# Attention, quantized product and gate per chunk: the order of K and V swapped, the output projection put ahead of the quantized product

### What does this kernel compute?

```python
def reference(x, Wq, Wk, Wv, Wo, rhs):        # x [16, 2048, 1024], all weights [1024, 1024]
    xn = layernorm(x)
    q, k, v = (heads(xn @ W.T) for W in (Wq, Wk, Wv))     # 16 heads of 64
    # a query sees the 128 keys that end at its own position:
    # chunks of 128 queries against the chunk before and their own, under a band mask
    s = merge(softmax(mask(q @ k.T / 8)) @ v) @ Wo.T
    # int8 product: rows of xn and columns of rhs scaled to +-127 and rounded
    f = (int8(xn / sx) @ int8(rhs / sr)) * sx * sr
    return x + s * silu(f)
```

### What does the change do?

The V projection now stands where K stood and writes to p_proj; K follows after both halves of AV; the output projection stands before ffn and no longer waits for the copy-out of V. The DVE step after ffn (L351) and the copy-out of K are each cut in two halves of 512 columns, and the Q, K and ffn products that reuse p_proj wait for the first half before their first matmul, and for the second half before the second. On ACT the copy-out of V now follows the second exponential, then come quantization and the sum of squares, and only then the copy-out of K and the two copies that lay out Q (L412, L414). The order of the other DVE steps and of the DMA issues on SP is the same.

```diff
--- before.py
+++ after.py
@@ -349,8 +349,12 @@
                     if c >= 1:
                         W(vector, "a", ("silu", c - 1))
                     I(lambda c=c: vector.scalar_tensor_tensor(
-                        scr[:, GPRE:GPRE + 1024], p_proj[:, 0:1024],
-                        sm[:, LS[c % 2]:LS[c % 2] + 1], scr[:, RSB:RSB + 1024],
+                        scr[:, GPRE:GPRE + 512], p_proj[:, 0:512],
+                        sm[:, LS[c % 2]:LS[c % 2] + 1], scr[:, RSB:RSB + 512],
+                        ALU.mult, ALU.mult), "v", ("ffne0", c))
+                    I(lambda c=c: vector.scalar_tensor_tensor(
+                        scr[:, GPRE + 512:GPRE + 1024], p_proj[:, 512:1024],
+                        sm[:, LS[c % 2]:LS[c % 2] + 1], scr[:, RSB + 512:RSB + 1024],
                         ALU.mult, ALU.mult), "v", ("ffne", c))
                 if 0 <= i < nchunk:
                     c = i
@@ -405,15 +409,16 @@
                       "a", ("e1", c))
                 if 0 <= i + 1 < nchunk:
                     c = i + 1
-                    W(scalar, "t", ("k", c))
-                    I(lambda: scalar.copy(bfp[:, KROW:KROW + 1024], p_proj[:, 0:1024]),
-                      "a", ("kte", c))
-                    Wv(scalar, f"trq{c % 2}", 16 * (c // 2 + 1))
-                    I(lambda c=c: scalar.copy(bfp[0:64, QTM[c % 2]:QTM[c % 2] + 1024],
-                                              bfp[0:64, QTF:QTF + 1024]))
+                    W(scalar, "t", ("v", c))
                     I(lambda c=c: scalar.copy(
-                        bfp[64:128, QTM[c % 2] + 1024:QTM[c % 2] + 2048],
-                        bfp[64:128, QTF:QTF + 1024]), "a", ("qtm", c))
+                        bass.AP(bfp, VS[c % 3], [[BFP_COLS, 128], [65, 8], [1, 64]]),
+                        bass.AP(p_proj, 0, [[1024, 128], [64, 8], [1, 64]])),
+                      "a", ("vev0", c))
+                    I(lambda c=c: scalar.copy(
+                        bass.AP(bfp, VS[c % 3] + 8 * 65,
+                                [[BFP_COLS, 128], [65, 8], [1, 64]]),
+                        bass.AP(p_proj, 512, [[1024, 128], [64, 8], [1, 64]])),
+                      "a", ("vev", c))
                 if 0 <= i + 2 < nchunk:
                     c = i + 2
                     W(scalar, "v", ("qrd", c))
@@ -427,24 +432,27 @@
                     SWS(lambda c=c: scalar.activation(
                         bfp[:, QB[c % 2]:QB[c % 2] + 1024], q32[:], AF.Copy,
                         bias=-MAGIC), "a", ("qbf", c))
-                if 0 <= i + 1 < nchunk:
-                    c = i + 1
-                    W(scalar, "t", ("v", c))
-                    I(lambda c=c: scalar.copy(
-                        bass.AP(bfp, VS[c % 3], [[BFP_COLS, 128], [65, 8], [1, 64]]),
-                        bass.AP(p_av, 0, [[1024, 128], [64, 8], [1, 64]])),
-                      "a", ("vev0", c))
-                    I(lambda c=c: scalar.copy(
-                        bass.AP(bfp, VS[c % 3] + 8 * 65,
-                                [[BFP_COLS, 128], [65, 8], [1, 64]]),
-                        bass.AP(p_av, 512, [[1024, 128], [64, 8], [1, 64]])),
-                      "a", ("vev", c))
                 if 0 <= i + 2 < nchunk:
                     c = i + 2
                     I(lambda c=c: scalar.activation(
                         scr[:, CEN[(c + 1) % 2]:CEN[(c + 1) % 2] + 1024],
                         scr[:, CEN[c % 2]:CEN[c % 2] + 1024], AF.Square,
                         accum_out=sm[:, SQS[c % 2]:SQS[c % 2] + 1]), "a", ("sq", c))
+                if 0 <= i + 1 < nchunk:
+                    c = i + 1
+                    W(scalar, "t", ("k", c))
+                    I(lambda: scalar.copy(bfp[:, KROW:KROW + 512], p_proj[:, 0:512]),
+                      "a", ("kte0", c))
+                    I(lambda: scalar.copy(bfp[:, KROW + 512:KROW + 1024],
+                                          p_proj[:, 512:1024]), "a", ("kte", c))
+                if 0 <= i + 1 < nchunk:
+                    c = i + 1
+                    Wv(scalar, f"trq{c % 2}", 16 * (c // 2 + 1))
+                    I(lambda c=c: scalar.copy(bfp[0:64, QTM[c % 2]:QTM[c % 2] + 1024],
+                                              bfp[0:64, QTF:QTF + 1024]))
+                    I(lambda c=c: scalar.copy(
+                        bfp[64:128, QTM[c % 2] + 1024:QTM[c % 2] + 2048],
+                        bfp[64:128, QTF:QTF + 1024]), "a", ("qtm", c))
                 if 0 <= i + 1 < nchunk:
                     c = i + 1
                     W(scalar, "v", ("ffne", c))
@@ -472,13 +480,14 @@
                                             start=True, stop=True)) for t in range(8)],
                 "t", ("rsb", 0))
 
-            def PROJ(c, name, lhs_t, lhs_base, rhs_t, rhs_base, pout=None):
-                po = p_proj if pout is None else pout
+            def PROJ(c, name, lhs_t, lhs_base, rhs_t, rhs_base, half1_wait=None):
                 mms = []
                 for kc in range(8):
                     for half in range(2):
+                        if kc == 0 and half == 1 and half1_wait is not None:
+                            mms.append(half1_wait)
                         mms.append(lambda kc=kc, half=half: tensor.matmul(
-                            po[:, half * 512:(half + 1) * 512],
+                            p_proj[:, half * 512:(half + 1) * 512],
                             lhs_t[:, lhs_base + kc * 128:lhs_base + kc * 128 + 128],
                             rhs_t[:, rhs_base + kc * 1024 + half * 512:
                                   rhs_base + kc * 1024 + half * 512 + 512],
@@ -534,10 +543,12 @@
                     if c == 0:
                         Wv(tensor, "lwq", 128)
                     if i >= 0:
-                        W(tensor, "v", ("ffne", i))
+                        W(tensor, "v", ("ffne0", i))
+                        PROJ(c, "q", bfp, XNT[c % 2], wbf, 0 * 8192,
+                             half1_wait=lambda i=i: W(tensor, "v", ("ffne", i)))
                     else:
                         W(tensor, "v", ("rsbe", 0))
-                    PROJ(c, "q", bfp, XNT[c % 2], wbf, 0 * 8192)
+                        PROJ(c, "q", bfp, XNT[c % 2], wbf, 0 * 8192)
                 if 0 <= i < nchunk:
                     W(tensor, "a", ("e0", i))
                     SCORES(i, 1)
@@ -545,38 +556,26 @@
                     c = i + 1
                     W(tensor, "a", ("qte", c))
                     if c == 0:
-                        Wv(tensor, "lwk", 128)
-                    PROJ(c, "k", bfp, XNT[c % 2], wbf, 1 * 8192)
+                        Wv(tensor, "lwv", 128)
+                    PROJ(c, "v", bfp, XNT[c % 2], wbf, 2 * 8192)
                 if 0 <= i < nchunk:
                     c = i
                     W(tensor, "a", ("e1", c))
                     W(tensor, "v", ("e0m", c))
                     AVS(c, 0)
-                if 0 <= i + 1 < nchunk:
-                    c = i + 1
-                    if c >= 2:
-                        W(tensor, "v", ("comb", c - 2))
-                    if c == 0:
-                        W(tensor, "v", ("rsrow", 0))
-                        Wv(tensor, "lwv", 128)
-                    PROJ(c, "v", bfp, XNT[c % 2], wbf, 2 * 8192, pout=p_av)
-                if 0 <= i < nchunk:
-                    c = i
                     W(tensor, "v", ("e1m", c))
                     AVS(c, 1)
                 if 0 <= i + 1 < nchunk:
                     c = i + 1
-                    W(tensor, "a", ("kte", c))
-                    Wv(tensor, f"trql{c % 2}", 16 * (c // 2 + 1))
+                    W(tensor, "a", ("vev0", c))
                     if c == 0:
-                        Wv(tensor, "trs", 128)
-                    PROJ(c, "ffn", bfp, QLT[c % 2], qrhs, 0)
+                        Wv(tensor, "lwk", 128)
+                    PROJ(c, "k", bfp, XNT[c % 2], wbf, 1 * 8192,
+                         half1_wait=lambda c=c: W(tensor, "a", ("vev", c)))
                 if 0 <= i < nchunk:
                     c = i
                     Wv(tensor, f"trao{c % 2}", 16 * (c // 2 + 1))
-                    if c + 1 < nchunk:
-                        W(tensor, "a", ("vev", c + 1))
-                    else:
+                    if c >= 1:
                         W(tensor, "v", ("comb", c - 1))
                     if c == 0:
                         Wv(tensor, "lwo", 128)
@@ -590,6 +589,14 @@
                                     3 * 8192 + kc * 1024 + half * 512 + 512],
                                 start=(kc == 0), stop=(kc == 7)))
                     IMM(mms, "t", ("op", c))
+                if 0 <= i + 1 < nchunk:
+                    c = i + 1
+                    W(tensor, "a", ("kte0", c))
+                    Wv(tensor, f"trql{c % 2}", 16 * (c // 2 + 1))
+                    if c == 0:
+                        Wv(tensor, "trs", 128)
+                    PROJ(c, "ffn", bfp, QLT[c % 2], qrhs, 0,
```

(1 more changed line is left out.)

### What did one profiled run look like?

One profiled execution on the slowest core, in us unless ns is written; L12 is line 12 of the kernel. 1 busy time (PEld: TensorE's weight loads), 2 busy tenths in 40 slices (PEclk: granted clock), 3 DMA queues, 4 the chain that ended last, 5 costly groups with the idle time before them and its releaser, 6 DMA issues.

```text
span 914.4 us, 13201 instructions; the slowest of 8 cores (909.2 to 914.4 us)
## 1 busy us (share of the span) xinstructions
PE 669.7 (73%) x4625; PEld 344.0 (38%) x4625; DVE 519.8 (57%) x987; ACT 416.7 (46%) x417; POOL 17.7 (2%) x36
## 2 busy tenths in 40 slices
PE   0000268888888888888888888888888888888884
PEld 0000124444444444444444444444444444444442
DVE  4335414666666666666665556666666666566632
ACT  0000145555555555555555455555555555555540
POOL 7000000000000000000000000000000000000000
PEclk9999998999999999999999999999999999999995
DMA  8991723334444444344434344334444444353321
GB/s 159 187 190 47 161 44 67 94 91 99 104 104 105 105 104 104 97 100 93 91 83 104 93 105 99 93 93 98 104 104 105 104 104 105 95 102 81 81 38 56
DMA packets 193041, 91.28 MB, mean 100 GB/s; under 512 B 179272, under 2 KB 179656, under 8 KB 192976
## 3 DMA queue, kind: packets, MB, share of 16 engines
q1 hardware_dynamic: 188368, 82.04, 38.6%
q0 software_dynamic: 4608, 8.39, 5.9%
HBM read 37.98 MB, written 16.78 MB: 60 GB/s over the span
## 4 chain that ended last, share of the span: by engine, by line
PE 28%; ACT 26%; DMA 17%; DVE 15%; issue 10%; SPq 2%; DVEq 1%; ACTq 0%
PE p_proj L480 26%; DMA bfp<-bfp 11%; DMA scr<-rhst 6%; ACT q32t L424 4%; ACT bfp L427 4%; ACT bfp L396 4%; ACT scr L444 4%; ACT bfp L412 4%; ACT bfp L414 4%; DVE bfp L287 3%; ACT bfp L433 2%; DVE sm L281 2%; DVE sm L275 2%; DVE sm L278 2%; ACT bfp L437 2%
## 5 line engine op out<-in xcount | busy, mean ns | idle before, releaser
L480 PE MATMUL p_proj<-wbf,bfp 128*128 128x512 bf16 x1024 | 235.7, 384 | 80.6 <-DMA bfp<-bfp 54.0
L480 PEld LDWEIGHTS p_proj<-wbf,bfp 128*128 128x128 bf16 x1024 | 96.6, 98 | 199.7 <-issue 96.3
L586 PE MATMUL p_av<-wbf,bfp 128*128 128x512 bf16 x512 | 118.3, 385 | 60.4 <-DMA bfp<-bfp 60.4
L451 ACT ACTIVATE scr<-scr 128x1024 f32<-128x1024 f32 x32 | 33.8, 1057 | 186.2 <-DVE scr L351 186.2
L480 PE MATMUL p_av<-wbf,bfp 128*128 128x512 bf16 x512 | 115.8, 379 | 0.0
L480 PE MATMUL p_proj<-qrhs,bfp 128*128 128x512 bf16 x512 | 115.8, 379 | 0.0
L336 DVE RECIPROCAL sm<-p_sc 128x16 f32<-128x16 f32 x32 | 8.3, 258 | 157.2 <-PE p_sc L519 157.2
L586 PEld LDWEIGHTS p_av<-wbf,bfp 128*128 128x128 bf16 x512 | 48.4, 98 | 129.9 <-issue 78.5
L396 ACT CAST bfp<-p_proj 128x1024 bf16<-128x1024 f32 x32 | 32.4, 1012 | 117.4 <-PE p_proj L480 117.4
L424 ACT ACTIVATE q32t<-scr,sm 128x1024 int32<-128x1024 f32 x32 | 36.8, 1148 | 91.3 <-DVE bfp L309 90.5
L331 DVE TENSOR_TENSOR bfp<-bfp,mstd_s 128x2048 bf16<-128x2048 bf16 x60 | 71.3, 1223 | 6.4 <-ACT bfp L403 6.0
(11 more groups left out here) (60 smaller groups left out, 770.1 us busy)
## 6 DMA issues: line engine op xcount, KB each, us to landing
scr<-x SPq DMA_DIRECT2D x32, 512.0 KB, 4.2
y<-scr SPq DMA_DIRECT2D x32, 512.0 KB, 3.0
scr<-rhst SPq DMA_DIRECT2D x8, 512.0 KB
bfp<-bfp SPq DMA_TRANSPOSE x160, 3.2
wbf<-wqt POOLq DMA_DIRECT2D x8, 256.0 KB, 15.4
wbf<-wkt POOLq DMA_DIRECT2D x8, 256.0 KB, 26.4
wbf<-wvt POOLq DMA_DIRECT2D x8, 256.0 KB, 36.3
wbf<-wot POOLq DMA_DIRECT2D x8, 256.0 KB, 46.4
```

What stands on the lines that cost most here:

```text
L480: mms.append(lambda kc=kc, half=half: tensor.matmul(po[:, half * 512:(half + 1) * 512], lhs_t[:, lhs_base + kc * 128:lhs_base + kc * 128 + ...
L586: mms.append(lambda kc=kc, half=half, c=c: tensor.matmul(p_av[:, half * 512:(half + 1) * 512], bfp2[:, AOT[c % 2] + kc * 128:AOT[c % 2] + ...
```

### How fast was the old version?

| | value |
|---|---|
| time, median of 3 runs | 917.43 us (916.78 to 917.44) |
| the profiled execution | 916.04 us |
| its span, slowest core (3) | 914.4 us (cores 909.2 to 914.4) |
| granted TensorE clock, by core | 0.983 to 0.987 |
| PE / DVE / ACT busy | 669.7 / 519.8 / 416.7 us |
| one chunk of the steady loop | 24.3 to 24.5 us |
| PE waits between 200 and 850 us, for a DMA | 48.2 us at L586, 41.1 us at L480 |
| PE waits there, for ACT L396 | 9.6 us |

### What happened to the run time?

Run time went up by 1.7%.

| | before | after |
|---|---|---|
| time, median | 916.68 us (915.44 to 917.44, and once 955.22; 8 runs) | 931.69 us (930.82 to 934.25, 8 runs) |
| ratio after / before | | 1.0169 (95%: 1.0156 to 1.0182) |
| span, slowest core | 914.4 us | 932.2 us (cores 922.9 to 932.2) |
| granted TensorE clock, by core | 0.983 to 0.987 | 0.982 to 0.991 |
| PE / DVE / ACT busy | 669.7 / 519.8 / 416.7 us | 686.5 / 523.7 / 418.1 us |

The run of 955.22 us was in a slower state that some executions of any kernel show, and the ratio leaves it out. The changed kernel is 15 us slower, about half a microsecond in each of some 30 chunks. First the timeline of one chunk of the changed kernel, on its slowest core (start us, us, engine, line, operation, operands, and in brackets the idle time before it with what the profile names as its end).

A forecast was written before the change was run, and what follows sets the result against it. A closed ring from DVE's masks through AV, transpose, output projection and ffn was to bound a chunk: terms sum to 25.07 us, taken as 24.95, about 0.5 longer, 14.5 us over some 29 chunks; 931 us, range 922 to 939.

The forecast's parts named there:

- a new ring through the output projection: TensorE and DVE: ffn behind the output projection, which waits for the transpose, closes a loop; sum 25.07 us, taken as 24.95.
- ACT's copies leave the old ring: ACT: 3.1 us of K's copy-out and Q's layout, between the end of K and the quantization, are taken out.
- the old ring: Before: transposed rows, Q, its copy-out, K, ACT's work, sum of squares, LN2, next transpose; 24.5 us, falling to about 21.4.
- DVE from ffn's step to the end of the masks: DVE from L351 to the last mask: 11.47 us without a gap worth naming, plus an estimated 0.1 for splitting L351.
- The hand-over to the second half of AV: From the end of DVE's masks to TensorE's second half of AV: about 0.3 us.
- From there to the issue of the transpose: From the first matmul of AV's second half to the issue of the transpose: 2.42 us.
- from the issue of the transpose to the output projection: TensorE's output projection waits for the transposed attention output: 3.45 us from the transpose's issue.
- output projection, ffn and hand-over together: TensorE's last terms of the loop: output projection 3.63 us, ffn 3.7 with the hand-over to DVE; together 7.33.
- the transpose would have less company in the queue: Transpose in the new kernel: fewer neighbours in its queue, so 24.95 us was taken instead of the sum 25.07.
- both lengths of a chunk: One chunk was taken as 24.5 us before and 24.95 after, about 0.5 us longer over some 29 chunks.
- about a microsecond back: Tail of the kernel: the last chunks have no LN1 and may give back a microsecond or so.
- The halves: DVE's step after ffn (L351): splitting it in two adds an estimated 0.1 us to DVE's stretch.

### Why was the prediction right?

The forecast was slower, 931 us within 922 to 939, by a new ring through the output projection. The measured time is 931.69 us, against 916.68 for the kernel before. The mechanism was the forecast one; that the number came out within 1 us was in part luck, as shown below.

**The main cause.** The output projection was put ahead of the quantized product (ffn) in TensorE's order. It must wait for the transposed attention output; ffn, which used to run during that wait, now comes after both; DVE's step on ffn, the combination, the gate, the first half of the layer norm and the next masks all come after ffn; and the next attention output needs those masks. This closed ring takes 24.59 us and is what a chunk takes. With only ffn put back ahead of the output projection, and all else of the change kept, the kernel took 869.95 us: 62 us faster than the whole change. So that one swap costs about 7%, and what surrounds it gains 5.2% over the kernel before.

**"ACT's copies leave the old ring": held.** Before, TensorE waited 41.1 us between 200 and 850 us for the transposed normalized rows of Q. After, that wait is gone. The forecast that this ring would fall to 21.4 us was not measured, since another ring bound each time. With ffn put back ahead of the output projection a chunk took 22.77 us, and TensorE had no wait for those rows there either, so the old ring was shorter than that. An estimate from rows of that kernel: Q starts at 503.19, the transpose of the next rows is issued at 521.83, and with the 3.45 us that it took before from this issue to Q (500.07 to 503.52) the old ring is 22.1 us, 0.7 us longer than forecast.

**The terms of the new ring: each within 0.17 us.** DVE from ffn's step to the end of the masks was taken as 11.57 us and took 11.49. The hand-over to the second half of AV was taken as 0.3 and took 0.15. From there to the issue of the transpose it was 2.42 and 2.41, from the issue of the transpose to the output projection 3.45 and 3.28, output projection, ffn and hand-over together 7.33 and 7.26. The sum was 25.07, and the ring takes 24.59. The forecast took off 0.12 us because the transpose would have less company in the queue. Over the profiled core the 3.45 us became 3.3 in most chunks, and the next transpose is issued 2.9 us behind it instead of 1.3; that fits, but its cause wasn't isolated.

**What was off: both lengths of a chunk.** For before, the chunk whose rows were read took 24.51 us; most take 24.1. For after, 24.95 was taken; most take 24.6. Both were 0.35 to 0.4 too long, and only their difference, 0.45 forecast against 0.5 measured, carried the sum. This is where luck came in: 24.1 for before with 24.95 for after would have given 0.85 us in 30 chunks, about 943 us, outside the range. From the Q of chunk 1 to the Q of chunk 31 the profiled cores take 727.7 us before (138.37 to 866.10) and 743.1 after (138.82 to 881.91): 15.4 us more in 30 passes, close to 30 times 0.5. Parts that cancel stand behind this number. In 30 chunks counted from the second half of AV (L336 to L336), the same cores take 725.3 us before and 743.4 after, 18.1 us more: 15 at half a microsecond each, and for the rest mainly two long chunks of 26.92 and 26.68 us at a lower granted clock, which the kernel before does not have. The first pass gives some of it back, since before its Q took 6.01 us instead of 3.61. What the 17.8 us between the two spans have beyond the 15.4 lies ahead of it (0.5) and behind it (2.0), where the forecast had expected about a microsecond back.

**DVE's stretch is half of the ring** (11.49 of 24.59 us). With the first half of the layer norm moved from between the gate and the masks into the idle time ahead of ffn's step, and the output projection still first, the kernel took 892.20 us, 39 us less than the changed kernel. The changed kernel's wait of TensorE for the masks, 31.3 us between 200 and 850 us, is then gone, since the masks are done before V is, and most chunks take 23.17 us.

**The halves are not the cause.** They were taken as 0.1 us on DVE's stretch. With them undone most chunks took 24.47 us instead of 24.60, and the kernel 925.98 us, still 0.9% slower than before (interval 0.7% to 1.1%). Nor is it the copy-out of K, which now stands late in ACT's order: in the chunk read, ACT had been idle for 1.14 us when K ended and the copy began, and between 200 and 850 us TensorE has no wait for that copy.

**The K/V swap fills the wait for the transpose.** In the changed kernel K is behind both halves of AV and fills most of the transpose, so TensorE idles only 1.6 to 2.3 us ahead of the output projection in the steady loop, and the granted clock behind that gap is 1.00 in all but two of the chunks of the profiled core. With the output projection put first alone, in the kernel before, V stands ahead of the second half of AV and nothing fills the transpose: TensorE idled 5.1 to 6.1 us in each chunk and then ran at a granted clock of 0.50 to 0.65, and the time was 1090.39 us in one run. The changed kernel differs from that one by the halves and by ACT's order too; that it is the swap that keeps it from those 1090 us is read from these gaps and was not run by itself.

**What stays open.** Undoing the halves gave back 5.7 us. 0.13 us a chunk explains 4 of them, and fewer long chunks at a lower clock (two instead of ten over the eight cores) about 2; why there are fewer is open.

### What carries over to other kernels?

Where every engine has a fixed order, follow each wait once around the loop, through the program order of the engines as well as through the data. A chunk takes as long as the longest closed ring, and work that waits for a slow transfer belongs behind the work that can run meanwhile, not ahead of it. Shortening the ring that binds today (here by 3.1 us of ACT's copies) gains only down to the next ring, so take the length of that one before the order of anything is changed.

Read the length of a chunk over many chunks, not from the one whose rows are at hand. And when a view names as the end of a wait an instruction that the waiting one doesn't depend on, look for the transfer that was issued a landing time before.

### What did the runs show of the hardware that was not expected?

A gap in TensorE's work of some 2 us also brought the half clock now and then. In the changed kernel the output projection took 5.30 us once, instead of 3.61, after an idle time of 2.24 us (start us, us, engine, line, operation, operands, idle time before it):

```profile
549.76 5.30 PE L585 MATMUL p_av<-wbf,bfp 128*128 128x512 bf16 x16 [2.24 <-DVE sm L278]
```

The stretches around it, with the busy time and count of PE, PEld, DVE, ACT and POOL, the granted clock, the DMA share and GB/s:

```profile
543.00:549.70 6.70, 4.10 (x32) 1.98 (x32) 3.63 (x15) 5.09 (x8) 0.00 (x0) 1.00 0.31 40
549.70:553.80 4.10, 4.04 (x11) 1.53 (x12) 1.09 (x4) 0.97 (x1) 0.00 (x0) 0.58 1.05 150
```

The granted clock was 0.58 in the 4.1 us behind the gap, and that chunk took 26.92 us instead of 24.60. The length of the gap alone does not decide it. These are four output projections of the same core:

| start, us | idle ahead of it, us | granted clock in the 4 us from 0.1 us before the start |
|---|---|---|
| 400.82 | 2.27 | 1.00 |
| 499.94 | 1.96 | 1.00 |
| 549.76 | 2.24 | 0.58 |
| 601.23 | 2.00 | 0.57 |

The other gaps of the steady loop on that core were 1.6 to 1.8 us and left the clock at 1.00. What made the difference at some 2 us was not tried.
